# Ramps, feed-forward buffers, clearing and output product of a fused image-and-text block, and five image pairs moved

### What does this kernel compute?

```python
img = patchify(x) @ W.T + b; cls = class_token; tokens = concat(cls, img) + pos_emb   # 64 x 197 x 192
h = 2 * emb[x_txt] + P                                                                # 64 x 77 x 192
for _ in range(2):
    q, k, v = split(h, 3)
    Q, K, V = heads12(relu(q @ Wq + bq)), heads12(relu(k @ Wk + bk)), heads12(relu(v @ Wv + bv))
    o = softmax(Q K^T / sqrt(192)) V
    t = batchnorm(h + o, g1, b1)                     # statistics over all 64 x 77 rows
    h = batchnorm(t + (t @ Wf + bf), g2, b2)
h = concat(tokens, h)                                # 64 x 274 x 192
x1 = layernorm(h)
q, k, v = elu(x1 @ Wq) + 1, elu(x1 @ Wk) + 1, x1 @ Wv    # causal linear attention, 4 heads of 64
h = h + (causal_linear(q, k, v) @ Wo) * sigmoid(x1 @ Wg)
x2 = layernorm(h); n = x2 * rsqrt(mean(x2^2)) * ln_w
e, p = argmax / max of softmax(n @ w_router)         # 16 experts, at most 64 rows of one sequence each
out = h + x2 + p * (relu(n @ wi[e]) @ wo[e], or n for a row that was not routed)
```

### Which lines change?

Forty-four image pairs stay at the start. Two of the last five are made after the attention of each layer, and one after the feed-forward steps of layer 0. The affine is left out ahead of layer 0, and split ahead of layer 1 (four sequences, then sixty); the first scores of a layer come ahead of the second projection. The feed-forward steps have four sets of buffers in place of two. The fusion stage loads its first two images ahead of the weights, and clears only what needs it, part of that on VectorE. The output product goes to other banks, in another order of its matmuls, with waits of its own. Cut to its core:

```diff
-        tb = S.sb("tb", [128, 2, 2, FCOL])
+        tb = S.sb("tb", [128, 4, 2, FCOL])
+        F_PS = [(ps_s[:, 0, :], ps_s[:, 2, :]), (ps_s[:, 1, :], ps_s[:, 3, :]), (ps_pt[:, 0, :], ps_pt[:, 1, :]), (ps_q, ps_k)]
+        LATE = 5
...
             for layer in range(LAYERS):
-                pool.wait_ge(base_low, layer + 1)
-                pool.wait_ge(base_high, layer + 1)
+                if layer:
+                    pool.wait_ge(base_low, 2 * layer - 1)
+                    pool.wait_ge(base_high, 2 * layer - 1)
+                else:
+                    pool.wait_ge(embedded, BATCH + 2)
                 carry(pool, passed_pool)
                 stage(0, 0)
                 stage(2, 1)
+                if layer:
+                    pool.wait_ge(base_low, 2 * layer)
+                    pool.wait_ge(base_high, 2 * layer)
                 turns(pool, layer, turn)
...
+            for u in range(IPAIRS - LATE):
+                take_image(u, (ps_q, ps_k)[u % 2])
...
                 act.wait_ge(aff2_ready, layer + 1)
-                act.activation(h[:, 0, :], h[:, 0, :], ACT.Identity, scale=aff2[:, 0, 0:1],
-                               bias=aff2[:, 1, 0:1]).then_inc(base_low, 1)
+                if layer:
+                    act.activation(h[:, 0, cols(0, 4)], h[:, 0, cols(0, 4)], ACT.Identity, scale=aff2[:, 0, 0:1],
+                                   bias=aff2[:, 1, 0:1]).then_inc(base_low, 1)
                 q_relu(pair0, 0)
                 k_relu(pair0, 0)
+                if layer:
+                    act.activation(h[:, 0, cols(4, BATCH - 4)], h[:, 0, cols(4, BATCH - 4)], ACT.Identity, scale=aff2[:, 0, 0:1],
+                                   bias=aff2[:, 1, 0:1]).then_inc(base_low, 1)
                 turns(act, layer, turn)
+                u = IPAIRS - LATE + 3 * layer
+                take_image(u, ps_q)
+                take_image(u + 1, ps_pt[:, 1, :])
                 act.wait_ge(aff1_ready, layer + 1)
-                with act.Fori(0, FSTEPS // 2) as j:
+                with act.Fori(0, FSTEPS // 4) as j:
...
+                if layer == 0:
+                    take_image(u + 2, ps_s[:, 0, :])
...
-            for u in range(IPAIRS):
-                image_rows(u)
+            for u in range(IPAIRS - LATE):
+                image_rows(u, (ps_q, ps_k)[u % 2])
...
             def turn(b, n, pair, k, quad):
+                if has(b, 0) and not has(b, -1):
+                    pe.wait_ge(q_made, pair + 1)
+                    pe.wait_ge(k_made, pair + 1)
+                    scores(k)
                 if k % 2 == 0 and has(b, 2):
                     if has(b, -2):
                         pe.wait_ge(v_made, 2 * pair)
                         pe.wait_ge(exp_done, n - 1)
-                    else:
-                        pe.wait_ge(q_made, pair + 1)
-                        pe.wait_ge(k_made, pair + 1)
                     project(pair + 1, 1 - k // 2)
                     if not has(b, -1):
                         keep_busy(4)
...
                 keep_busy(6)
                 project(layer * PAIRS, 0)
                 turns(pe, layer, turn)
+                u = IPAIRS - LATE + 3 * layer
+                pe.wait_ge(v_made, (layer + 1) * BATCH)
+                image_rows(u, ps_q)
+                pe.wait_ge(exp_done, (layer + 1) * BATCH)
+                image_rows(u + 1, ps_pt[:, 1, :])
+                pe.wait_ge(image_copied, u + 2)
+                with pe.Fori(0, FSTEPS // 4) as j:
+                    for par in range(4):
...
+                        first, second = F_PS[par]
...
+                if layer == 0:
+                    pe.wait_ge(u_made, layer * FSTEPS + FSTEPS - 3 + 4)
+                    image_rows(u + 2, ps_s[:, 0, :])
+                    pe.wait_ge(image_copied, u + 3)
...
# fusion stage, SyncE: the images of sequences 0 and 1, ahead of ten of the twelve loads
+            sp.wait_ge(image_clear, 1)
+            for b in range(2):
+                load_image(b, b)
...
# GpSimd
+            pool.memset(image[:], 0.0).then_inc(image_clear, 1)
             pool.memset(pad_ids[:], NO_ROW).then_inc(made, 1)
-            for t in (image,):
+            for t in (at, xT[:, :, :, SEQ:PADT], qk[:, :, :, SEQ:PADT], oT[:, :, SEQ:PADT], nT[:, :, SEQ:PADT]):
                 pool.memset(t[:], 0.0).then_inc(made, 1)
-            for t in (h, th, den):
-                pool.memset(t[:], 1.0).then_inc(made, 1)
-            for t in (xT, qk, oT, nT, rt, at, st):
-                pool.memset(t[:], 0.0).then_inc(made, 1)
-            pool.memset(va[:], 1.0).then_inc(made, 1)
+            for t in (rt[:, :, :, 2 * D + 1:ROW],):
+                pool.memset(t, 0.0).then_inc(made, 1)
...
# VectorE
+            dve.memset(h[64:CH, :, 2, :], 1.0).then_inc(made, 1)
+            dve.memset(nT[64:128, 1, 0:SEQ], 0.0).then_inc(made, 1)
+            dve.memset(va[96:128, :, :, :, :], 1.0).then_inc(made, 1)
+            dve.memset(va[0:96, :, :, :, AD:AD + 1], 1.0).then_inc(made, 1)
...
# TensorE: queries_keys, between wq and wk; then the turn
+                if finished:
+                    pe.wait_ge(y_read, m - 1)
...
-                    if c:
-                        pe.wait_ge(h2_ready, i - 2)
...
-                    mm.then_inc(oT_turned, 1)
+                        mm.then_inc((oT_turned, oT_turned_high)[k], 1)
...
                     pe.wait_ge(oT_ready, i - 1)
-                    pe.wait_ge(oT_high, i - 1)
-                    for n in range(NC_):
-                        bank, col = (B[2], n * D) if n < 2 else (B[1], 0)
-                        for k in range(2):
+                    if a:
+                        pe.wait_ge(xT_lo, i + 1)
+                        pe.wait_ge(xT_hi, i + 1)
+                    for k in range(2):
+                        if k == 1:
+                            pe.wait_ge(oT_high, i - 1)
+                        for n in range(NC_):
+                            bank, col = (B[5], n * D) if n < 2 else (B[6], 0)
                             mm = pe.matmul(bank[0:CH, col:col + D], oT[:, k, C_OFF[n]:C_OFF[n] + CH], wo[:, k, :],
-                                           start=(k == 0), stop=(k == 1))
+                                           start=(k == 0 and col == 0), stop=(k == 1), skip_group_check=True)
                     mm.then_inc(y_done, 1)
```

More of the change, by code:

```diff
@@ L284, in _, with take_image @@
             act.wait_ge(cleared, 4)
-            for u in range(IPAIRS):
+            def take_image(u, bank):
                 act.wait_ge(image_made, u + 1)
@@ L289, in _ @@
                     act.wait_ge(image_out[u % 2], 16 * (u // 2))
-                act.activation(image[:, u % 2, :, :], (ps_q, ps_k)[u % 2][:, 0:2 * D].rearrange("p (a n) -> p a n", a=2),
+                act.activation(image[:, u % 2, :, :], bank[:, 0:2 * D].rearrange("p (a n) -> p a n", a=2),
                                ACT.Copy).then_inc(image_copied, 1)
@@ L344, in _ @@
                 act.wait_ge(aff2_ready, layer + 1)
-                act.activation(h[:, 0, :], h[:, 0, :], ACT.Identity, scale=aff2[:, 0, 0:1],
-                               bias=aff2[:, 1, 0:1]).then_inc(base_low, 1)
+                if layer:
+                    act.activation(h[:, 0, cols(0, 4)], h[:, 0, cols(0, 4)], ACT.Identity, scale=aff2[:, 0, 0:1],
+                                   bias=aff2[:, 1, 0:1]).then_inc(base_low, 1)
                 q_relu(pair0, 0)
                 k_relu(pair0, 0)
+                if layer:
+                    act.activation(h[:, 0, cols(4, BATCH - 4)], h[:, 0, cols(4, BATCH - 4)], ACT.Identity, scale=aff2[:, 0, 0:1],
+                                   bias=aff2[:, 1, 0:1]).then_inc(base_low, 1)
                 turns(act, layer, turn)
+                u = IPAIRS - LATE + 3 * layer
+                take_image(u, ps_q)
+                take_image(u + 1, ps_pt[:, 1, :])
                 act.wait_ge(aff1_ready, layer + 1)
-                with act.Fori(0, FSTEPS // 2) as j:
-                    for par in range(2):
-                        q = 2 * j + par
+                with act.Fori(0, FSTEPS // 4) as j:
+                    for par in range(4):
+                        q = 4 * j + par
                         act.wait_ge(u_made, layer * FSTEPS + q + 1)
@@ L375, in turn_rows, with image_rows @@
                 pe.transpose(ps_s[0:D1, g % 2, TXT:2 * TXT], rows[:, par, g, D0:D], ident[0:TXT, 0:TXT]).then_inc(rows_turned, 1)
-            def image_rows(u):
+            def image_rows(u, bank):
                 pe.wait_ge(patches_in[u % IRING], 16 * (u // IRING + 1))
@@ L383, in image_rows @@
                     for k in range(KP):
-                        mm = pe.matmul((ps_q, ps_k)[u % 2][:, a * D:(a + 1) * D], xk[:, u % IRING, a, k, :], wt[:, k, :],
+                        mm = pe.matmul(bank[:, a * D:(a + 1) * D], xk[:, u % IRING, a, k, :], wt[:, k, :],
                                        start=(k == 0), stop=(k == KP - 1))
                 mm.then_inc(image_made, 1)
```

(76 more changed lines are left out.)

### What did one profiled run look like?

One profiled execution on the slowest core, in us unless ns is written; L12 is line 12 of the kernel. 1 busy time (PEld: TensorE's weight loads), 2 busy tenths in 40 slices (PEclk: granted clock), 3 DMA queues, 4 the chain that ended last, 5 costly groups with the idle time before them and its releaser, 6 DMA issues. The chain is left out here.

```text
span 2808.2 us, 83430 instructions
## 1 busy us (share of the span) xinstructions
PE 2650.7 (94%) x31036; PEld 2293.9 (82%) x31036; DVE 1687.6 (60%) x4767; ACT 1051.9 (37%) x2855; POOL 1422.7 (51%) x2080
## 2 busy tenths in 40 slices
PE   8998998899858999999999999999939999999998
PEld 8997885588626888888888888888839999999998
DVE  2106996699844778877788778777733333333332
ACT  1115664466524544445444544444401111111111
POOL 4402442144412766676667766676654444444443
PEclk9999998999978999999999999999959999999999
DMA  8970000000010111212121112111125556555663
GB/s 258 266 232 4 0 0 1 1 0 0 1 33 19 39 52 51 63 46 57 55 63 55 57 51 55 47 49 41 51 65 188 198 187 196 192 200 192 197 190 102
DMA packets 152495, 249.63 MB, mean 89 GB/s; under 512 B 47659, under 2 KB 112184, under 8 KB 152242
## 3 DMA queue, kind: packets, MB, share of 16 engines
q1 hardware_dynamic: 90530, 101.62, 12.8%
q10 hardware_dynamic: 35360, 99.89, 11.1%
q0 software_dynamic: 26352, 44.60, 4.6%
HBM read 185.06 MB, written 65.69 MB: 89 GB/s over the span
## 5 line engine op out<-in xcount | busy, mean ns | idle before, releaser
L1364 POOL DMA_INDIRECT out<-m_ob,m_ids x153 | 158.5, 1036 | 341.7 <-DVE m_ob L1499 336.6
L1397 ACT ACTIVATE m_hidT<-m_u 128x384 f32<-128x384 f32 x153 | 75.4, 493 | 473.0 <-PE m_u L1449 473.0
L1487 DVE TENSOR_SCALAR m_hidT<-m_u 128x384 f32<-128x384 f32 x153 | 85.3, 558 | 276.9 <-PE m_u L1449 276.9
L1443 PE MATMUL m_u<-m_xa,m_wi 128*128 128x128 f32 x1836 | 231.1, 276 | 1.6 <-ACT m_xa L1401 1.6
L1443 PEld LDWEIGHTS m_u<-m_xa,m_wi 128*128 128x128 f32 x1836 | 225.9, 193 | 2.2 <-issue 2.2
L819 POOL DMA_INDIRECT expert_table<-f_tid_i,f_slot x192 | 193.6, 1008 | 58.4 <-issue 53.2
L539 DVE TENSOR_REDUCE t_top<-t_scores 77x12 f32<-77x924 f32 x128 | 140.6, 1099 | 115.0 <-PE t_scores L419 115.0
L805 POOL TENSOR_TENSOR f_rs<-f_ve,f_minus_half 99x3 f32<-99x3 f32 x64 | 55.6, 868 | 279.6 <-DVE f_ve L1194 279.6
L982 PE MATMUL f_quad<-f_wv,f_xT 128*99 128x256 f32 (+1 forms) x768 | 196.7, 391 | 0.0
L828 POOL TENSOR_SCALAR f_ob<-f_rt 99x192 f32<-99x192 f32 x192 | 178.6, 942 | 15.5 <-DVE f_rt L1249 12.8
L1356 POOL DMA_INDIRECT m_rows<-token_rows,m_ids x153 | 155.1, 1014 | 53.8 <-issue 49.8
(11 more groups left out here) (252 smaller groups left out, 7018.4 us busy)
## 6 DMA issues: line engine op xcount, KB each, us to landing
m_wi<-in_wi ACTq DMA_DIRECT2D x153, 576.0 KB
t_patches<-in_patches SPq DMA_DIRECT2D x49, 768.0 KB, 5.4
token_rows<-f_rt SPq DMA_DIRECT2D x64, 150.0 KB
token_rows<-f_rt SPq DMA_DIRECT2D x64, 148.5 KB
image_rows<-t_image ACTq DMA_DIRECT2D x49, 192.0 KB, 5.2
f_image<-image_rows SPq DMA_DIRECT2D x128, 73.5 KB
token_rows<-f_rt SPq DMA_DIRECT2D x64, 116.7 KB
out<-f_ob SPq DMA_DIRECT2D x64, 74.2 KB
```

The source lines that it names most:

```text
L1364: pool.indirect_dma_start(out=out.rearrange("b t n -> (b t) n"), out_offset=bass.IndirectOffsetOnAxis(ap=idt[:, p:p + 1], axis=0), in_=ob[ ...
L1443: pe.matmul(ps_u[f // HC][:, c * TILE:(c + 1) * TILE], wi[:, w, f * 128:(f + 1) * 128], xa[:], start=(c == 0), stop=False, skip_group_chec ...
```

### How long did it take before?

| what | value |
|---|---|
| median of 3 runs | 2808.63 us (2806.92 to 2808.71) |
| the profiled execution's own time | 2810.05 us |
| its span in the profile | 2808.2 us |
| mean granted TensorE clock | 0.971 of full |
| busy: PE, PEld | 2650.7 us (94%), 2293.9 us (82%) |
| busy: DVE, POOL, ACT | 1687.6 us (60%), 1422.7 us (51%), 1051.9 us (37%) |

### Did it help?

The edit saved 1.3% of the run time.

The changed kernel took 2772.34 us (median; 2768.78 to 2775.49) against 2808.67 for the kernel before (one run more than above): 36.3 us less, ratio 0.9872 (0.9855 to 0.9889). The prediction was 2767, range 2748 to 2785. The execution profiled took 2768.78 us (span 2767.0), so its trace adds up to a little more gain (41.2 us) than the medians.

A forecast was written before the change was run, and what follows sets the result against it. The prediction took TensorE (busy 94%) to bound nearly all of the kernel, with most of the change acting on ramps and gaps between stages. Its terms, 20.3 - 1 + 6 + 5 + 5 + 6 = 41 us, gave 2767 us, range 2748 to 2785.

The forecast's parts named there:

- Five pairs fewer at the start: Start of the kernel: image pairs run back to back at 4.06 us each, so five fewer take 20.3 us off.
- The pairs nearly free in the gaps: Gaps after each layer's attention: two pairs, 8.1 us, about fit into 9.12 us; fifth beside second affine; 1 us lost.
- The hope that the first steps would then be faster: Feed-forward starts: if a low clock makes the pairs overrun by 1 to 3 us, faster first steps give that back.
- Ramps: Starts of both layers: first scores about 8 us sooner in layer 0, 6 us counted; layer 1, affine on sixty sequences remaining, 5 us.
- Feed-forward buffers: Feed-forward steps: weight load waits 0.48 us for the buffer; four sets save 0.15 us in each of 32 steps, 5 us.
- entry of the fusion stage: Fusion stage's first tile: with short clearing and early images only the weights hold it; 6 us gained.
- Output product: Fusion stage's turns: gate already read ahead of the key matmuls, so the new wait is free; product equally long, 0 us.
- the feared 1 us a turn: Strongest way to end slower: product's new waits hold TensorE 1 us more in each of 64 turns, 64 us, giving 2831 us.

### Why was the prediction right, and where its terms were not?

The kernel became 36.3 us faster, 2808.67 to 2772.34, inside the predicted range of 2748 to 2785 and 5 us above the predicted 2767. Two causes carry it, each shown by putting it back alone: the five image pairs taken from the start are worth 17.9 us (with all pairs at the start the kernel took 2790.24), and the shorter ramps of the two text layers 15.3 us: with the full pass of scale and shift ahead of both layers and the first scores behind the second projection again, it took 2787.6. Everything else together (four sets of buffers, the new entry of the fusion stage and the new output product) is worth 4.0 us (alone, on the kernel before: 2805.03 against 2809.07). The three add up to 37.2 us, close to the 36.3, so they hardly overlap. Each of the three is uncertain by a few us: the runs of one kernel spread by 2 to 7 us.

- **Five pairs fewer at the start, 20.3 us.** Right in mechanism, a little large: the last image came 18.8 us sooner.
- **The pairs nearly free in the gaps, 1 us lost in all.** This step was mis-sized: with the five pairs left out altogether the kernel took 2767.42, 4.9 us less (2.2 us less between two single traces). The prediction compared 8.1 us of matmuls with 9.12 us of TensorE's gap, and did not follow the pair further. Behind its matmuls stand ScalarE's copy and store, and ScalarE is also the engine that starts the feed-forward. In layer 0 the scale and shift that it applies there were ready at 439.78, the copy ran at 440.20, and the first step began at 442.61, 1.3 us later than it would have. In layer 1 the clock had already fallen before the pair (0.66 granted in the stretch ahead, with TensorE busy 3.38 of 5 us), so the first pair took 5.86 us instead of 4.17, and the step was 3.0 us late. The next pair took 4.06 us at 1.00. In the four traces that have pairs in these gaps the delay was 1.3 to 1.7 us in layer 0 and 1.3 to 3.0 us in layer 1.
  The Trainium skill, TensorE: Matmul & The Clock Gate, Part 1 (The HAM clock gate), says that the low clock is the default and that activity lifts it. This trace agrees on the lifting, with 5.86 us for the first pair, which began at the low clock, and 4.06 us for the same work right behind it.
  The hope that the first steps would then be faster held in part: the feed-forward steps took 0.4 to 0.6 us less a layer than without the pairs, as the first ones behind a pause of 2.45 us again ran mostly at the low clock (0.57 granted in layer 0). One trace of the same text stage, that of the kernel with the old entry of the fusion stage, kept 1.00 over this pause, and its steps of layer 0 took 2.0 us less. The fifth pair gave back more than the prediction saw: with it, layer 1 started at 1.00 granted instead of 0.57, and its first scores were read 1.4 us sooner.
- **Ramps, 6 and 5 us.** Right in mechanism, too small in sum: 11 us forecast, 15.3 measured. Over all eight traces the ramp of layer 0 was on average 8.4 us shorter up to the fifth turn, and that of layer 1 4.3 us, so the term of layer 0 was the one too small. In the trace of the changed kernel layer 0's attention ended with 9.9 us more lead than the images had given it: 8.0 us until the first scores, and the rest in the turns, where this kernel was granted 1.00 and the kernel before fell to 0.50 for some us. Some of the measured 15.3 us may be clock too: in the kernel with the old ramps the first turns of layer 0 took 2.8 us longer than the same code in the kernel before, with 0.50 granted for some 8 us. In layer 1 the first scores were read 6.7 us sooner, of which 2.7 were lost again in the attention. VectorE waited 4.25 us for the second scores there and 2.67 us in layer 0: in both they now stand behind the second projection, and in layer 1 also behind ScalarE's 4.27 us of scale and shift for sixty sequences. The prediction had named both.
- **Feed-forward buffers, 5 us, and entry of the fusion stage, 6 us.** These two terms were too large: together they measured 4.0 us (1.7 to 6.7). For the buffers the reading was wrong: the wait of 0.48 us ahead of a step's weight load was not for the buffer, as it is still 0.47 us with four sets. Only 0.12 us in every second step went, about 2 us in all by an estimate from the rows. At the entry the first tile came 12.5 us into its stage instead of 17.7, but what that is worth is open: with the old entry alone put back (all clearing on GpSimd, the first images loaded last) the kernel took 2774.02, within the spread of the changed kernel's own runs, while its trace kept the whole delay of 5 us to the end.
- **Output product, nothing.** Right: with the old product put back the kernel took 2772.30, and from the fourth to the last of the 64 tiles it took 1116.8 us with the old one and 1116.2 with the new one. The new waits cost nothing either, as the gate was read at 1457.87, ahead of the key matmuls at 1458.43; the feared 1 us a turn did not come.

So the total was close because errors of both signs met, which is luck. By the kernels that put parts back, the pairs gave 17.9 us against 19.3 forecast, the ramps 15.3 against 11, and the rest 4.0 against 11.

### What carries over to other kernels?

Work put into an engine's gap is as cheap as the whole chain behind it allows: count not only the matmuls but the copy and the store, and ask whether the engine that does them is the one that ends the gap. Work right ahead of a stage can also pay, by the clock at which the stage starts. A pass over all data ahead of a pipelined stage can be split, so that the first item starts at once; but where the rest of the pass stands on an engine that the second item needs, some of the lead is lost (here 1.6 us of 6.7). What a local lead of a few us is worth must be measured on the whole kernel, with enough runs: with the buffers, the entry and the product alone changed, one pair of traces showed 8.3 us, and the medians of 11 and 15 runs 4.0.

### What did the runs show of the hardware?

- Whether the clock outlasts a short pause differed between traces of the same text stage. Behind two pairs at 1.00 granted TensorE stood for 2.45 us. In the changed kernel's layer 0 the stretch from 442 to 446 behind it was granted 0.57, and the first two instructions took 1.40 us. In the kernel with the old entry of the fusion stage, whose text stage is the same code, the stretch from 445 to 449 was granted 1.00, and the same two took 0.79 us. Timeline and windows of that kernel:

```profile
445.07 0.79 PE L521 MATMUL t_scores<-t_tb,t_wf 128*128 128x308 f32 x2 [2.45 <-ACT t_tb L376]
...
445.00:449.00 4.00, 3.93 (x13) 2.01 (x14) 1.13 (x3) 3.40 (x8) 0.00 (x0) 1.00 0.54 210
```

- The clock can fall while TensorE works in short pieces. In the changed kernel's layer 1 it was 0.66 with TensorE busy 3.38 of 5 us, and it rose within the pair behind them; at the same place of layer 0 it stayed at 1.00 with TensorE busy 3.51 of 6 us. What makes the difference is not shown.
- The same stage started at different clocks in kernels whose turns have the same code: 0.83 in the first 59 us from the first tile with all pairs first, 0.88 in the changed kernel. The first three turns then took 51.1 and 49.1 us. Differences of 2 us between two single traces of this kernel can come with that alone.
